# Passage from routing to the experts: row numbers of the first eight tiles made apart from the other 97, Gelu's table load placed earlier, constant products on TensorE

**Profiler page.** One profiled execution on the slowest core, in us unless ns is written; L12 is line 12 of the kernel. 1 busy time (PEld: TensorE's weight loads), 2 busy tenths in 40 slices (PEclk: granted clock), 3 DMA queues, 4 the chain that ended last, 5 costly groups with the idle time before them and its releaser, 6 DMA issues. The chain is left out here.

```text
span 1904.5 us, 37710 instructions
## 1 busy us (share of the span) xinstructions
PE 1688.9 (89%) x10846; PEld 1183.9 (62%) x10846; DVE 1402.6 (74%) x3850; ACT 1106.3 (58%) x2386; POOL 1212.2 (64%) x1141
## 2 busy tenths in 40 slices
PE   6679889899898988989989798837999999999997
PEld 5445455455554645545555454625898898898995
DVE  6787778778687876887868778996666666666664
ACT  3556667667676666775767665773434434434343
POOL 1377777777777777777777777202566665665653
PEclk9889989989899998998999999977999999999999
DMA  8654555555555555545555453592333233333322
GB/s 282 215 147 123 143 167 145 137 154 143 167 145 134 156 142 167 146 132 155 145 167 145 127 139 104 218 351 77 48 52 52 47 53 51 48 53 49 49 44 32
DMA packets 124146, 240.41 MB, mean 126 GB/s; under 512 B 25064, under 2 KB 82996, under 8 KB 122772
## 3 DMA queue, kind: packets, MB, share of 16 engines
q0 software_dynamic: 62800, 147.76, 32.9%
q1 hardware_dynamic: 51816, 80.51, 12.9%
q10 hardware_dynamic: 9340, 9.73, 1.5%
HBM read 195.47 MB, written 43.30 MB: 125 GB/s over the span
## 5 line engine op out<-in xcount | busy, mean ns | idle before, releaser
L1142 POOL DMA_INDIRECT gather_ring<-node_table,src_slot x879 | 836.8, 952 | 270.6 <-issue 254.1
L1270 PE MATMUL bank<-gather_ring,onehot 128*128 128x264 f32 x1758 | 563.4, 403 | 51.1 <-DVE gather_ring L1194 50.3
L1236 PE MATMUL bank<-ones 128*128 128x512 bf16 x1787 | 558.0, 392 | 51.3 <-ACT gather_ring L1312 39.7
L1270 PEld LDWEIGHTS bank<-gather_ring,onehot 128*128 128x128 f32 x1758 | 293.8, 194 | 259.7 <-DVE gather_ring L1194 214.7
L1166 DVE TENSOR_TENSOR acc<-acc,bank 128x264 f32 x879 | 371.5, 423 | 14.1 <-PE bank L1270 13.1
L1194 DVE TENSOR_TENSOR gather_ring<-gather_ring,bank 128x256 f32<-128x256 f32 x879 | 363.3, 414 | 0.3 <-ACT bank L1311 0.3
L2164 POOL DMA_INDIRECT out_rows<-y,token_idx x105 | 202.7, 1930 | 218.1 <-DMA out_rows<-y,token_idx 155.7
L2133 ACT ACTIVATE hid<-bank,cols 128x256 f32<-128x256 f32 (+1 forms) x448 | 209.9, 550 | 148.5 <-PE bank L2074 145.6
L1236 PEld LDWEIGHTS bank<-ones 128*128 128x128 bf16 x1787 | 171.1, 100 | 199.5 <-issue 80.1
L2074 PE MATMUL bank<-xe,w_hi 128*128 128x256 f16 (+1 forms) x1792 | 285.3, 268 | 1.7 <-DVE xe L1996 1.5
L2091 PE MATMUL bank<-w,hid_hi 128*128 x1680 | 278.4, 273 | 0.0
(11 more groups left out here) (320 smaller groups left out, 1999.1 us busy)
## 6 DMA issues: line engine op xcount, KB each, us to landing
stage<-in_L_ffn_W SPq DMA_DIRECT2D x16, 1024.0 KB
dst_row<-dst_rows SPq DMA_DIRECT2D x110, 128.0 KB, 3.5
gather_ring<-node_table,src_slot POOLq DMA_INDIRECT x879
w_split<-w_out SPq DMA_DIRECT2D x32, 256.0 KB, 3.1
w<-w_split SPq DMA_DIRECT2D x8, 1024.0 KB, 9.8
node_table<-acc ACTq DMA_DIRECT2D x24, 264.0 KB
r_ring<-in_x_lanes SPq DMA_DIRECT2D x7, 896.0 KB, 8.1
xt<-in_x_lanes SPq DMA_DIRECT2D x24, 256.0 KB, 4.7
```

Of the source, the lines that this page charges most:

```text
L1142: e.indirect_dma_start(out=gather_ring[:, b % GB, j, :], out_offset=None, in_=node_table, in_offset=bass.IndirectOffsetOnAxis(ap=src_slot[ ...
L1236: e.matmul(to[:, :].rearrange("p (k n) -> p k n", k=2), halves[:, 0:P], halves.rearrange("p (a n) -> p a n", a=1).broadcast_to([P, 2, 2 * ...
L1270: e.matmul(bank[AGG[s % len(AGG)]][:, 0:ROW], onehot[:, b % OHB, j, :], gather_ring[:, b % GB, j, :], start=True, stop=True).then_inc(summ ...
```

**Old kernel.**

| what | value |
|---|---|
| median of three runs | 1908.13 us (1907.54 to 1909.66) |
| profiled execution, its own time | 1906.79 us |
| span in its trace | 1904.5 us |
| granted TensorE clock, mean of the span | 0.952 |
| busy: PE, DVE, ACT, POOL | 89%, 74%, 58%, 64% |
| chain that ended last: PE L2074 (first product of the experts) | 14% of the span |
| chain that ended last: PE L2091 (second product) | 14% of the span |
| stretch 1340 to 1400 us: PE busy, clock | 60.00 of 60 us, 1.00 |

**Computes.**

```python
x = x + gnn(layernorm(x), src, dst, W, att_src, att_dst, bias, gamma, beta)   # attention, batch norm
xt = layernorm(x)
probs = softmax(xt @ Wr + br)                       # 8 experts
top_p, top_idx = top_k(probs, 2)
weights = top_p / top_p.sum(-1)
xn = normalise(xt)
for e in range(8):
    xe = xn * ln_g[e] + ln_b[e]
    h  = gelu(xe @ W1[e] + b1[e])                   # 256 -> 1024, exact gelu
    y[e] = h @ W2[e] + b2[e]                        # 1024 -> 256
out = x + xt + sum over the two chosen experts of weights * y[expert]
```

**Change tried.** VectorE's work on the slots that needs only the counts (`both_halves`, `slot_odd`, the first comparison and its sum) goes in front of the wait for the LIST bank. The row numbers are then made in two calls of `token_list`: tiles 0 to 7 first, tiles 8 to 104 after `expert_of_slot`. GpSimd starts its first gathers after the first call (`idx_made` 1) and waits for the second behind the gathers of four slots. ScalarE applies Gelu to one column, with the table load that this brings, before its wait, and issues the `b2` load after the second call instead of after `expert_of_slot`. TensorE runs 12 products of constants into an idle bank before `turn(0)` and 4 between `turn(0)` and the wait for the experts; `keep_clock` was there before, and each of its products is 128x128 by 512 columns in bf16.

```diff
--- before.py
+++ after.py
@@ -1756,38 +1756,46 @@
                                 spot16[:, 0, c, tiles(g)].rearrange("p (a n) -> p a n", a=1).broadcast_to([P, P, NG]),
                                 ALU.is_equal).then_inc(hots_made, 1)
 
-            def blocks(ap):
-                return ap.rearrange("p (b t) -> p b t", t=FT)
+            def slots_of(cum):
+                return cum.rearrange("p (a h) -> p a h", a=1).broadcast_to([P, FS, NE])
+
+            def along(ap):
+                return ap.rearrange("p (s a) -> p s a", a=1).broadcast_to([P, FS, NE])
+
+            chain(e, e.tensor_single_scalar(both_halves, halves_up, 2.0, ALU.mult))
+            vector_order.of(e.tensor_scalar(slot_odd[:, :], slot_odd[:, :], pairs, None, ALU.subtract))
+            tt(eq[:, :, :], along(slot_tile[:, :]), slots_of(both_halves), ALU.is_ge)
+            vector_order.of(e.tensor_scalar(slot_odd[:, PAIRS_F:FS], slot_odd[:, PAIRS_F:FS], far1, None, ALU.subtract))
+            reduce_e(slot_e[:, 0, :], eq[:, :, 0:LAST_E], ALU.add)
+            chain(e, e.scalar_tensor_tensor(slot_e[:, 0, :], eq[:, :, LAST_E], -float(LAST_E), slot_e[:, 0, :],
+                                            ALU.mult, ALU.add))
+
+            def blocks(ap, n):
+                return ap.rearrange("p (b t) -> p b t", t=n)
 
             parts = eq[:, :, :].rearrange("p s h -> p (s h)")[:, 0:BLOCKS * FT]
             spare = same[:, :, :].rearrange("p e n -> p (e n)")
             got, blank_tok = spare[:, 0:FT], spare[:, FT:2 * FT]
+
+            def token_list(ts):
+                n = ts.stop - ts.start
+                lists = blocks(bank[LIST][:, 0:BLOCKS * FT], FT)[:, :, ts]
+                mine_of = blocks(parts[:, 0:BLOCKS * n], n)
+                chain(e, e.scalar_tensor_tensor(mine_of, lists, 0.0, list_off[:, :, ts], ALU.is_gt, ALU.mult))
+                chain(e, e.scalar_tensor_tensor(mine_of, lists, KEPT_DOWN, mine_of, ALU.mult, ALU.add))
+                chain(e, e.tensor_reduce(got[:, ts], mine_of.rearrange("p b t -> p t b"), AX.X, ALU.add))
+                chain(e, e.tensor_scalar(blank_tok[:, ts], got[:, ts], 0.0, blank_at[:, 0:1], ALU.is_equal, ALU.mult))
+                e.scalar_tensor_tensor(token_idx[:, ts], got[:, ts], -1.0, blank_tok[:, ts], ALU.add, ALU.add
+                                       ).then_inc(idx_made, 1)
+
             e.wait_ge(route_done, LISTED)
-            lists = blocks(bank[LIST][:, 0:BLOCKS * FT])
-            chain(e, e.scalar_tensor_tensor(blocks(parts), lists, 0.0, list_off[:, :, :], ALU.is_gt, ALU.mult))
-            chain(e, e.scalar_tensor_tensor(blocks(parts), lists, KEPT_DOWN, blocks(parts), ALU.mult, ALU.add))
-            chain(e, e.tensor_reduce(got, parts.rearrange("p (b t) -> p t b", t=FT), AX.X, ALU.add))
-            chain(e, e.tensor_scalar(blank_tok, got, 0.0, blank_at[:, 0:1], ALU.is_equal, ALU.mult))
-            e.scalar_tensor_tensor(token_idx[:, :], got, -1.0, blank_tok, ALU.add, ALU.add).then_inc(idx_made, 1)
-
-            def slots_of(cum):
-                return cum.rearrange("p (a h) -> p a h", a=1).broadcast_to([P, FS, NE])
-
-            def along(ap):
-                return ap.rearrange("p (s a) -> p s a", a=1).broadcast_to([P, FS, NE])
-
-            chain(e, e.tensor_single_scalar(both_halves, halves_up, 2.0, ALU.mult))
-            tt(eq[:, :, :], along(slot_tile[:, :]), slots_of(both_halves), ALU.is_ge)
-            reduce_e(slot_e[:, 0, :], eq[:, :, 0:LAST_E], ALU.add)
-            vector_order.of(e.scalar_tensor_tensor(slot_e[:, 0, :], eq[:, :, LAST_E], -float(LAST_E), slot_e[:, 0, :],
-                                                   ALU.mult, ALU.add))
-            chain(e, e.tensor_scalar(slot_odd[:, :], slot_odd[:, :], pairs, None, ALU.subtract))
-            chain(e, e.tensor_scalar(slot_odd[:, PAIRS_F:FS], slot_odd[:, PAIRS_F:FS], far1, None, ALU.subtract))
+            token_list(slice(0, XR))
             tt(eq[:, :, :], along(slot_odd[:, :]), slots_of(odd_up), ALU.is_ge)
             reduce_e(slot_e[:, 1, :], eq[:, :, :], ALU.add)
             tt(slot_e[:, 0, :], slot_e[:, 0, :], slot_e[:, 1, :], ALU.add)
             chain(e, e.tensor_single_scalar(expert_of_slot_f[:, :], slot_e[:, 0, :], float(LAST_E), ALU.min))
             e.tensor_copy(expert_of_slot[:, :], expert_of_slot_f[:, :]).then_inc(experts_known, 1)
+            token_list(slice(XR, FT))
 
         def tensor_stage3(e):
             e.wait_ge(chunk_kept, KD * CHUNKS)
@@ -1874,7 +1882,8 @@
                 e.wait_ge(hots_used, TOP * (last // NG + 1))
                 e.activation(segment_rows[0:k, q, :], bank[q % SEGMENTS][0:k, 0:P], ACT.Copy, scale=1.0 / KEPT_DOWN
                              ).then_inc(segments_kept, 1)
-            e.wait_ge(experts_known, 1)
+            e.activation(table_seed[:, :], ones[:, 0:1], ACT.Gelu)
+            e.wait_ge(idx_made, 2)
             e.dma_start(b2_all[:, :, :].rearrange("p e d -> p (e d)"),
                         b2.rearrange("e d -> (e d)").rearrange("(a n) -> a n", a=1).broadcast_to([P, NE * D])
                         ).then_inc(b2_loaded, 16)
@@ -2095,7 +2104,9 @@
 
             for i in range(2):
                 e.wait_ge(rows_stored[i], (STORED[0], ROWS_STORED)[i])
+            keep_clock(e, 12, idle_bank)
             turn(0)
+            keep_clock(e, 4, idle_bank)
             e.wait_ge(experts_known, 1)
             hidden(0, (0,))
             turn(1)
@@ -2115,7 +2126,6 @@
                     e.wait_ge(hidden_done, 2 * (s - 1))
                 e.activation(xe[:, q, 0:KD, 0:w], turned_rows(s), ACT.Copy).then_inc(xe_hi_made, 1)
 
-            e.activation(table_seed[:, :], ones[:, 0:1], ACT.Gelu)
             copy_input(0)
             for s in range(FS):
                 w = width(s) * P
```

More of the change, by code:

```diff
@@ L1779, in vector_route @@
             chain(e, e.tensor_single_scalar(both_halves, halves_up, 2.0, ALU.mult))
+            vector_order.of(e.tensor_scalar(slot_odd[:, :], slot_odd[:, :], pairs, None, ALU.subtract))
             tt(eq[:, :, :], along(slot_tile[:, :]), slots_of(both_halves), ALU.is_ge)
+            vector_order.of(e.tensor_scalar(slot_odd[:, PAIRS_F:FS], slot_odd[:, PAIRS_F:FS], far1, None, ALU.subtract))
             reduce_e(slot_e[:, 0, :], eq[:, :, 0:LAST_E], ALU.add)
-            vector_order.of(e.scalar_tensor_tensor(slot_e[:, 0, :], eq[:, :, LAST_E], -float(LAST_E), slot_e[:, 0, :],
-                                                   ALU.mult, ALU.add))
-            chain(e, e.tensor_scalar(slot_odd[:, :], slot_odd[:, :], pairs, None, ALU.subtract))
-            chain(e, e.tensor_scalar(slot_odd[:, PAIRS_F:FS], slot_odd[:, PAIRS_F:FS], far1, None, ALU.subtract))
+            chain(e, e.scalar_tensor_tensor(slot_e[:, 0, :], eq[:, :, LAST_E], -float(LAST_E), slot_e[:, 0, :],
+                                            ALU.mult, ALU.add))
+            def blocks(ap, n):
+                return ap.rearrange("p (b t) -> p b t", t=n)
+            parts = eq[:, :, :].rearrange("p s h -> p (s h)")[:, 0:BLOCKS * FT]
+            spare = same[:, :, :].rearrange("p e n -> p (e n)")
+            got, blank_tok = spare[:, 0:FT], spare[:, FT:2 * FT]
+            def token_list(ts):
[8 more added lines that the diff above has]
+                                       ).then_inc(idx_made, 1)
+            e.wait_ge(route_done, LISTED)
+            token_list(slice(0, XR))
             tt(eq[:, :, :], along(slot_odd[:, :]), slots_of(odd_up), ALU.is_ge)
```

**Effect.** The edit hardly moved the run time (-0.16%).

With the change the kernel takes 1904.08 us (median of 13 executions, 1902.41 to 1906.00), the kernel before 1907.40 us (13 executions, 1904.44 to 1909.94). The ratio is 0.9984, with a 95% interval of 0.9977 to 0.9991: 3.0 us less by the ratio, and between 1.7 and 4.4 us by the interval.

A forecast was written before the change was run, and what follows sets the result against it. A short serial passage (row numbers, gather, first slot turned and split) was taken to bound the kernel where the change acts; 1.1 - 0.2 + 1.3, about 2.2 to 2.5 us saved, gave 1905.7 us, range 1903.2 to 1908.2.

The forecast's parts named there:

- Row numbers of eight tiles first: Before the first gather, five operations on few columns take about 1.1 us instead of 2.75; gather and `turn(0)` 1.1 us sooner.
- The table load: ScalarE's load of Gelu's table, ending near 1307.8, would then have been on the path; with the change it leaves it.
- The grant falls all the same: On TensorE the 12 constants end near 1301.6, some 4 us of idling follow, and the clock grant still falls, later.
- The grant's return: TensorE's full clock returns about 3 us sooner than before, inside the first 24 products, which gains 1.3 us.
- The delay by the four products: The four constants behind `turn(0)` on TensorE may hold `hidden(0)` back by 0.2 us.
- The limit of the other branch: If the clock is full throughout the first 24 products, the gain is 3.8 to 4.1 us, limited by the second slot's rows.
- The way to a slower kernel: Earlier `b2` load crowds the second slot's gathers and constants hold back `turn(0)`: about 1910 us; chance of slower 0.04.

**Why the time came out inside the range, and which term was too small.**

The passage is, in every trace, the time from the start of line 1743's product on VectorE to the start of the second 24 products with W1. Starts below are from that same point. Each figure of a passage is from one execution's trace.

**The cause of the gain.** The passage is 3.77 us shorter (30.36 and 26.59 us): 1.65 us of it come from the sooner rows and the other edits without constants, and 2.12 us from the constants, behind which the clock comes back sooner. With all sixteen constant products taken out of the changed kernel, the first 24 products started 1.46 us sooner than before but still took 5.30 us, and the passage was 28.71 us; with them in, the 24 took 2.90 us. Four of the sixteen do the second part: with only the four, placed between `turn(0)` and `hidden(0)`, the passage was 26.62 us. That kernel took 0.9987 (0.9978 to 0.9996) of the time before, the whole change 0.9984 (0.9977 to 0.9991); with none of the sixteen the ratio was 0.9999 (0.9990 to 1.0008). The timed gain is so clear for the whole change and for the four; how it divides rests on the traces.

**Row numbers of eight tiles first: right.** The forecast was a first gather and a `turn(0)` 1.1 us sooner. `turn(0)` began at 21.81 us before and at 20.37 us after: 1.44 us sooner. From the reading of the list to the first gather it is 1.43 us where there were 3.05, and the list is read 0.4 us later for the work put in front, forecast as 0.6. The five small operations took 1.13 us (1302.66 to 1303.79), forecast as 1.1. The first gather's own work on GpSimd was 0.2 us shorter (1.30 and 1.50 us), which the forecast did not have.

**The table load: right, and small.** It was forecast to be on the path if left in place. Moved, it ran from 1301.98 to 1303.26, long before the first copy at 1309.78. With the load put back in front of the first copy, the first 24 products began 0.2 us later (23.18 and 22.95 us). The Trainium skill, on the page "ScalarE: Activation LUTs", section "What ACT_TABLE_LOAD costs", has about 1283 ns for such a load; the traces show 1.28 us.

**The grant falls all the same: right, and for the 12 this decides it.** The grant is the clock that TensorE is given. The forecast was that the 12 products end long before the rows come and that the clock falls anyway. It did, at 1308.5, 3.4 us after the last of the 12 and 0.2 us before `turn(0)`, which so ran at 1.2 GHz (1.08 us, 1.09 before). With the 12 taken out and the four left, the passage was the same (26.62 and 26.59 us). Where the clock was kept up to `turn(0)` by 28 products, `turn(0)` took 0.63 us.

**The grant's return: the term that was too small.** The prediction had the clock return about 3 us sooner, somewhere inside the first 24 products, and gave that 1.3 us. It returned 6.4 us sooner (23.6 and 30.0 us), 0.6 us into them, and they took 2.40 us less (5.30 - 2.90), `turn(1)` 0.13 us less. TensorE's unbroken work began 4.0 us sooner, with `turn(0)` at 20.37 us instead of the 24 products at 24.40; the other 2.4 us are that the clock came back sooner after such work had begun, 3.2 us instead of 5.6, and for this the prediction had no term. So the sum, 2.2 to 2.5 us in the forecast, is 1.44 - 0.20 + 2.40 + 0.13 = 3.77 us in this trace.

What the traces show of the return is what TensorE did before it. Where the four constants close the gap behind `turn(0)`, the clock came back 3.2 us after `turn(0)` had begun (the change), 2.9 us (only the four), 3.5 us (table load put back) and 5.2 us (the constants added to the kernel before). Where TensorE stood still behind `turn(0)`, the clock came back 5.6 us (the kernel before), 5.2 us (none of the constants) and 5.0 us (only the 12) after the 24 products had begun. With only the 12 this gap was 1.50 us, and the 24 took 5.22 us, although the clock had been full until inside `turn(0)`. From the start of the passage the four returns with the gap closed (23.2 to 27.1 us) are all sooner than the three with it open (27.6 to 30.0 us). So the clock is back sooner where unbroken work begins sooner, but by how much differs from trace to trace, and the 2.40 us of the change are in part luck: with the sixteen added to the kernel before, the same 24 products took 3.87 us, a gain of 1.43 us and near the forecast's 1.3. The Trainium skill, on the page "TensorE: Matmul & The Clock Gate", section "Part 1: The HAM clock gate", says that the monitor which sets the clock runs freely and isn't reset by a kernel's start. No trace shows the monitor; the returns 3.2 and 5.2 us after `turn(0)`, behind the same constants, are in keeping with it.

**How much the time says.** By the timed ratio the gain is 3.0 us (1.7 to 4.4), which holds the forecast's 2.2 to 2.5 us as well as the trace's 3.77. The predicted range, 1903.2 to 1908.2 us, also holds the 1907.40 us of the kernel before, so a time inside it says little of the mechanism.

**The delay by the four products: right.** The forecast was that the four constants may hold the first 24 products back by 0.2 us. Their work ends at 1311.45 by the profile's model, while the split ended at 1311.10; with all sixteen left out the 24 began 0.13 us behind the split.

**The limit of the other branch: right.** The prediction held that a full clock throughout would gain 3.8 to 4.1 us and be limited by the second slot's rows. With 28 products the clock was full throughout, the first half slot ended 0.75 us before those rows, and the passage was 26.56 us: 3.80 us shorter than before and no shorter than the change made it. The change has so already reached this limit in its trace.

**The way to a slower kernel: no slower kernel, but the second slot's rows did take longer.** The prediction named as a risk that the `b2` load, issued sooner, crowds the second slot's gathers. Before and after, the start of the second slot's last gather and the first use of its rows are:

```profile
1306.37 0.95 POOL L2143 DMA_INDIRECT xs<-x_rows,token_idx  x1 [0.30 <-issue]
...
1311.28 0.61 DVE L1989 SCALAR_TENSOR_TENSOR gate<-xs,expert_of_slot_f 128x2 f32<-128x2 f32 x2 [1.94 <-DMA xs<-x_rows,token_idx]
```

```profile
1308.20 0.95 POOL L2153 DMA_INDIRECT xs<-x_rows,token_idx  x1 [0.30 <-issue]
...
1314.21 0.36 DVE L1998 SCALAR_TENSOR_TENSOR gate<-xs,expert_of_slot_f 128x2 f32<-128x2 f32 x2 [3.03 <-DMA xs<-x_rows,token_idx]
```

The gather starts 1.45 us sooner (21.36 and 19.91 us), but the rows land only 0.35 us sooner (26.27 and 25.92 us), 6.01 us after its start instead of 4.91. The other traces agree: 5.20 us where the row numbers are made as before, 6.0 to 6.8 us in the other five with the row numbers in two calls. It cost nothing before, as TensorE was ready for these rows only at 29.70 us; now they are the limit. The `b2` load of 1 MB runs in this time in all of them. The Trainium skill, on the page "DMA: Bandwidth & Descriptors", section "Issuing engines are not separate DMA queues", says that transfers issued by different engines run on the same 16 DMA engines and interleave. The windows of the kernel after show these engines at a share of 1.02 and 0.96 from 1311 to 1313 us. That the load is what makes the rows late was not tried.

**Why the chances were right though the effect is real.** The prediction gave 0.74 to a time within 0.2%. TensorE has no gap for over 500 us behind the passage, so what is saved there reaches the end, but the 3.0 us of the ratio are 0.16% of 1907 us. From the start of the second 24 products to the end of the span it was 589.1 us before (1904.5 - 1315.37) and 588.4 us after (1903.3 - 1314.88): nothing was given back. In all eight traces this rest is 588.2 to 589.8 us.

**What to carry to other kernels.**

Constant work for the sake of the clock is worth trying where it closes a gap between two pieces of real work, not ahead of a long wait; here four products between the first transposes and the products that use them did as much as sixteen (passages of 26.62 and 26.59 us), and the twelve in front of a wait of 3.6 us added nothing to them and 0.44 us by themselves (28.27 and 28.71 us). Take the first few row numbers by themselves when a gather waits for a whole list; the gain is the difference between wide and narrow operations, here 1.6 us, less the 0.4 us by which the list is read later for the work moved in front of it. Where a change is worth 0.2% of the time, judge its parts by a stretch of the trace that starts behind the noise; the timed ratios, with intervals of 0.18%, could not tell three of the four parts from nothing.

**What the runs showed that I had not expected.**

- The stages in front, which are the same program, reached line 1743 between 1285.01 and 1290.15 us in the eight traces. That is more than the whole effect of the change and, for the most part, why the two spans differ by 1.2 us where the passage is 3.8 us shorter.
- The clock stayed at 2.4 GHz for different times after TensorE's last work: 2.4 us in the kernel before (work ends at 1298.99, fall at 1301.4), 3.4 us with the change (1305.02, 1308.5), 4.0 us without the sixteen products (1301.32, 1305.3).
- The clock does not weigh on all work alike: the first four transposes took 1.08 us at 1.2 GHz and 0.63 us at 2.4 GHz, a factor of 1.7, the 24 products 5.30 and 2.62 us, a factor of 2.0.
